# Repeated waits left out of an attention and experts kernel's TensorE program

**Profile.** How to read it: one execution, slowest core, us unless ns; L and a number is a source line. 1 busy time by engine, 2 the same in 40 slices (tenths; PEclk the granted TensorE clock), 3 DMA queues, 4 the chain that set the end, 5 groups by cost and what they waited for, 6 DMA issues and landing times.

```text
span 288.9 us, 6905 instructions
## 1 busy us (share of the span) xinstructions
PE 262.5 (91%) x2307; PEld 115.8 (40%) x2307; DVE 227.5 (79%) x312; ACT 244.4 (85%) x518; POOL 125.8 (44%) x260
## 2 busy tenths in 40 slices
PE   0868599999999999999999998999999999999996
PEld 0534355434344233334343443445523233433454
DVE  3663978999999999998999999995799898033342
ACT  1589876988999999999999998986689989898941
POOL 8386657363458418951135335246005414035020
PEclk9999889999999999999999999999999999999999
DMA  7537074110307103407371001023000300131307
GB/s 238 168 74 138 14 125 110 40 20 2 75 1 111 23 0 77 109 15 120 86 172 41 2 3 37 3 57 73 1 3 16 97 3 0 41 72 19 75 18 166
DMA packets 49106, 17.67 MB, mean 61 GB/s; under 512 B 43120, under 2 KB 48560, under 8 KB 49072
## 3 DMA queue, kind: packets, MB, share of 16 engines
q1 hardware_dynamic: 48384, 16.43, 26.8%
q10 hardware_dynamic: 688, 0.79, 0.8%
HBM read 4.46 MB, written 2.10 MB: 23 GB/s over the span
## 4 chain that ended last, share of the span: by engine, by line
PE 64%; DVE 12%; issue 8%; ACT 6%; POOL 5%; DMA 4%; POOLq 0%; SPq 0%; ACTq 0%
PE ps L808 18%; PE ps L790 13%; DVE PM L657 11%; PE ps L775 10%; PE ps L749 6%; PE ps L827 4%; ACT PR L543 3%; PE ps L848 3%; DMA HT<-HB 3%; PE ps L817 2%; PE ps L767 2%; PE ps L846 2%; PE ps L739 2%; DMA STACKS<-MIXED 1%; PE ps L835 1%
## 5 line engine op out<-in xcount | busy, mean ns | idle before, releaser
L543 ACT ACTIVATE PR<-ps,SCALE 128x512 f32<-128x512 f32 (+1 forms) x320 | 182.5, 654 | 15.7 <-PE ps L790 13.5
L657 DVE TENSOR_REDUCE PM<-ps 128x8 f32<-128x1024 f32 x144 | 167.8, 1218 | 9.0 <-PE ps L775 7.7
L453 POOL TENSOR_SCALAR_AFFINE_SELECT PR<-PR 128x512 f32<-128x512 f32 x64 | 39.8, 635 | 94.7 <-ACT PR L543 94.7
L808 PE MATMUL ps<-PR,VA 128*32 128x512 f32 (+3 forms) x768 | 78.1, 495 | 0.5 <-ACT OA L550 0.5
L790 PE MATMUL ps<-STACKS 64*128 64x512 f16 (+3 forms) x384 | 75.2, 327 | 2.9 <-ACT PR L543 1.4
L775 PE MATMUL ps<-STACKS 64*128 64x128 f16 (+2 forms) x640 | 59.2, 263 | 5.4 <-DVE PM L657 3.7
L790 PEld LDWEIGHTS ps<-STACKS 64*128 64x128 f16 x384 | 24.3, 93 | 57.0 <-ACT PR L543 43.6
L775 PEld LDWEIGHTS ps<-STACKS 64*128 64x128 f16 x640 | 27.1, 95 | 36.7 <-issue 32.1
L468 POOL TENSOR_TENSOR HB<-MIXED,GATE 128x512 bf16<-128x512 f32 x16 | 16.5, 1043 | 30.0 <-DVE MIXED L711 29.6
L808 PEld LDWEIGHTS ps<-PR,VA 128*32 128x32 f32 x768 | 17.0, 108 | 25.9 <-issue 21.1
L749 PE MATMUL ps<-WP,XT 128*128 128x392 f32 x64 | 25.7, 536 | 1.6 <-ACT XT L489 1.6
(11 more groups left out here) (92 smaller groups left out, 234.0 us busy)
## 6 DMA issues: line engine op xcount, KB each, us to landing
X<-x SPq DMA_DIRECT2D x8, 256.0 KB, 6.3
out<-X SPq DMA_DIRECT2D x16, 128.0 KB, 1.9
MIXED<-w SPq DMA_DIRECT2D x3, 512.0 KB, 3.8
STACKS<-MT SPq DMA_DIRECT2D x64, 2.0 KB
WP<-w_proj ACTq DMA_DIRECT2D x1, 392.0 KB, 4.3
WO<-wo ACTq DMA_DIRECT2D x1, 256.0 KB, 6.2
STACKS<-MIXED SPq DMA_TRANSPOSE x16, 3.6
MT<-MPW SPq DMA_TRANSPOSE x16, 2.5
```

What stands on the lines that cost most here:

```text
L453: mask = g.affine_select(out=blk, in_=blk, compare_op=ALU.is_ge, fill=0.0, base=0, pattern=[[0, GRP], [1, P]], channel_multiplier=-1)
L543: a.activation(PR[:, k % RING, j, 0:width], bank(step)[:, 0:width], ACT.Exp, scale=SCALE[:]).then_inc(s_exp, 1)
L657: v_.tensor_reduce(spots, two_banks(step).rearrange("p h (a s n) -> p h a s n", a=2, n=P), AX.X, ALU.max).then_inc(m_max, 1)
L808: mm = t_.matmul(o_bank[VW * j:VW * (j + 1), CHUNK - width:CHUNK], VA[:, b * KVH + grp, kb, :], PR[:, n % RING, j, at:at + width], start=i ...
```

**Starting point.**

- median of 3 runs: 290.84 us (290.82 to 291.76)
- profiled execution, first to last instruction: 288.9 us
- its own time beside the span: not recorded; the runs' median is 1.9 us above the span
- TensorE busy (multiplications): 262.5 us, 91%
- ScalarE busy: 244.4 us, 85%
- VectorE busy: 227.5 us, 79%
- GpSimd busy: 125.8 us, 44%

**Reference program.**

```python
q, k, v = heads of xn @ wq, xn @ wk, xn @ wv     # 16 query heads, 4 key heads, 16 wide
q, k = apply_rope(q), apply_rope(k)
attn = softmax(where(later key, -inf, q k^T / 4))
attention = (attn @ v) @ wo
...
scores = xn @ router_w.T; top 2 of 8 experts, softmax over the two
experts = sum over the two: score * (silu(xn @ w1[e]) * (xn @ w3[e])) @ w2[e]
```

**Patch.**

`after` remembers, for each engine and semaphore, the highest count that it has waited for, and leaves out a wait for no more than that. TensorE's waits in `bank_free`, for the stacks, for the values, for the experts' and the output's inputs go through it now. A product whose slot is masked waits for `masked` alone; the others wait for `s_exp` through `after`. A plain `wait_ge` neither looks at the record nor adds to it.

```diff
+        seen = {}
+
         def after(eng, s, count):
 
-            if count > 0:
+            if count > seen.get((id(eng), id(s)), 0):
                 eng.wait_ge(s, count)
+                seen[id(eng), id(s)] = count
...
             (kind, n), _ = before
-            nc.tensor.wait_ge(READ_OUT[kind], n + 1)
+            after(nc.tensor, READ_OUT[kind], n + 1)
...
-                    pe.wait_ge(stacked[0], 16 * ((tiles + 1) // 2))
+                    after(pe, stacked[0], 16 * ((tiles + 1) // 2))
                     after(pe, stacked[1], 16 * (tiles // 2))
...
-                    pe.wait_ge(s_exp, (n + 1) * GRP)
                     if i < DIAGONAL:
                         pe.wait_ge(masked, DIAGONAL * o + i + 1)
+                    else:
+                        after(pe, s_exp, (n + 1) * GRP)
                     if i == 0:
 
-                        pe.wait_ge(v_spread if b else v_taken, (c + 1) * CQ)
+                        after(pe, v_spread if b else v_taken, (c + 1) * CQ)
...
-                    pe.wait_ge(xb_sb, n + 1)
+                    after(pe, xb_sb, n + 1)
                     bank_free(step)
...
-                    pe.wait_ge(o_norm, (b * CHUNKS + i // CQ + 1) * KVH)
+                    after(pe, o_norm, (b * CHUNKS + i // CQ + 1) * KVH)
                     bank_free(step)
...
                     pe.wait_ge(a_sb, n + 1)
-                    pe.wait_ge(h_turned[n % 2], 16 * (n // 2 + 1))
+                    after(pe, h_turned[n % 2], 16 * (n // 2 + 1))
```

**Effect.** The kernel now needs 0.99% less time.

| | before | after |
|---|---|---|
| median of 4 runs each, same chip | 291.23 us (290.82 to 291.76) | 288.63 us (287.69 to 289.12) |
| ratio | | 0.9901 (95%: 0.9874 to 0.9927) |
| profiled execution, span | 288.9 us | 286.6 us (own time 288.36) |
| separate waits on TensorE, all lines | 479 | 110 |

The kernel is faster by 2.6 us, or 1.0%; 3.8 us were forecast. A second run of the changed kernel, with the experiments, gave 288.22 us and a ratio of 0.9902 (0.9883 to 0.9922).

What follows compares the result with a forecast made beforehand. TensorE, VectorE and ScalarE were taken to share the bound from 56 to 176 us, TensorE alone to 260. Gains of 0.3, 1.0, 1.0 and 1.5 sum to 3.8 us: 290.84 becomes 287.0 us, range 284.4 to 290.2.

Steps and rivals of the forecast that it cites:

- The mechanism and its price: Maxima steps waiting for their bank: fewer separate wait instructions, start 0.05 instead of 0.24 us after the reduction, gaining 0.19 each.
- The steps that are late because of separate instructions: On TensorE, 52 of 144 maxima steps plus three experts and flat steps, late by 7.8 us in all.
- the fourth rival: At bound maxima steps the remaining wait stays a separate instruction: 1.9 us gained, 288.9 us; chance 0.02.
- What was put at nothing: Products waiting for masks alone (at most 2.9 us) and ScalarE's repeated waits (at most 3.9) were taken as 0, hidden.
- The clock doesn't fall behind 56 us: TensorE's clock falling again behind 56 us would refute the forecast; a rival ending slower through clock falls had chance 0.04.
- What of it comes back: Sizing by stretch of how much lateness on the chain of waits becomes gain: 3.8 us in all.
- the 5.4 us on the chain: Part of the 7.8 us of TensorE lateness lying on the chain of waits that ended last.
- The first stretch: 56 to 116 us: 1.0 of 1.8 us gained, under VectorE's 1.24 us of idle time.
- The second: 116 to 176 us: 1.0 of 1.4 us gained, ScalarE, the least idle engine, having 2.0 us idle.
- The third: 176 to 260 us: 1.5 of 1.7 us gained, TensorE alone at its limit.
- The head: Before 56 us: 0.3 of 0.5 us gained, since it also waits for transfers and ScalarE.
- What would be late next: After the gain, VectorE's reduction is late next from 56 to 116 us, ScalarE's exponential from 116 to 176 us.

Runs made afterwards that it cites:

- the bank first: Changed kernel with both stack waits back in each maxima step, written behind the bank's wait, which rides on the weight load: 289.06 us, 0.9918 of the kernel before.
- all but the maxima: Changed kernel with its maxima steps put back to their four waits: 291.3 us, 0.9997 of the kernel before.
- quicker exponentials: Exponentials from the 19th product on over half their columns, in the kernel before (0.9962) and the changed kernel (0.9827); also called half the exponentials.
- half the reductions: VectorE's reductions taken over half of the keys, in the kernel before (0.9908) and in the changed kernel (0.9893).
- six waits: Kernel before with each maxima step's two bank waits written twice, so three separate instructions instead of two: 293.51 us, 1.0094.

**Why the prediction came out as it did.**

**The mechanism and its price held.** 479 separate instructions became 110 (forecast 476 to 107), and those at the line that the banks' waits share with others 102, where under 100 were forecast for the banks. 0.24 became 0.05 in the chain; by single steps the gain is 0.20 us where 0.19 was forecast. The order of the waits alone moves it between 57 and 146 ns. The steps that are late because of separate instructions were summed to 7.8 us; 8.27 were won. That the two are so near is in part luck. The prediction let a maxima step begin only when the scores step ahead of it had passed its columns, 0.22 us; 15 steps that began sooner than that, and so had nothing to win by this reading, won 1.8 us, and some of them begin 0.00 us behind the scores step now.

Two of the prediction's sums are off, without weight for the forecast: 7.8 less 5.4 leaves 2.4, not 2.5, and the chance of the fourth rival, whose 288.9 us lies within the forecast's range, is counted in the 0.70 already.

The prediction weighed a rule of the Trainium skill (page "TensorE: Matmul & The Clock Gate", section "Step-by-step: what each phase is for") by which weight loads are pulled ahead of running multiplications; from it the prediction drew that the waits would be over early and the gain nothing. The runs agree with that only where the step has something later to wait for: a running product (1.0 us with four waits or with one), or its own reduction, as with the bank first. A separate instruction that holds, and each one behind it, is paid with 0.10 us, and so is a met one right behind a weight load that was itself held. The Trainium skill's page "Perfetto Trace Analysis", section "Identifying Dependency Chains", says that an instruction that waits for several engines may have EventSemaphore instructions ahead of it with the additional conditions; the trace agrees (479 and 110), and the order of the waits decides which condition is additional.

**What was put at nothing was nothing within what can be told.** The products' masks and ScalarE's repeated waits: 0.9997 for all but the maxima, 0.6 us either way. The distance from an output product to the step behind it stays at 1.0 us (208.52 to 209.51 in the timeline above). The clock doesn't fall behind 56 us; its one fall lies at 34 to 40 us now, and costs the same.

The windows after around it, to be read beside the earlier trace rows:

```profile
34.00:36.00 2.00, 1.27 (x12) 0.66 (x12) 2.00 (x3) 1.58 (x4) 1.92 (x6) 0.92 0.00 0
36.00:38.00 2.00, 2.00 (x21) 1.38 (x22) 1.20 (x3) 2.00 (x7) 2.00 (x5) 0.50 1.33 73
38.00:40.00 2.00, 2.00 (x14) 1.18 (x10) 2.00 (x2) 0.05 (x1) 0.70 (x5) 0.73 0.72 158
```

With the lower level, 1.2 GHz, at one half of the upper, have 3.4 us at it; here 0.3 + 2.0 + 1.1 = 3.4.

**The step that was off is "What of it comes back".** It left 3.8 of the 5.4 us on the chain; 2.7 were kept in the profiles, 2.6 in the medians. The first stretch is right in its number (1.0 and 1.03), but by luck: 4.21 us were won there, not 1.8, and what was to limit it, VectorE's idle time, does not (see below). The second was sized by ScalarE's idle 2.0 us, of which 1.0 was taken; 0.65 came, since those 2.0 us are not free for the taking: a scores step behind a maxima step waits for its exponential (the pair of timelines at 139 us), and with quicker exponentials the stretch keeps 1.34. The third was called TensorE's alone, and 1.5 of 1.7 us taken; 1.56 were won there and 0.53 came back, 0.28 of it at scores steps. With quicker exponentials it keeps no more (1.09), so what binds that stretch beside TensorE stays open. The head was to give 0.3: nothing of it is seen, not even when the later rise of the clock that is told below is taken off.

What would be late next was named as VectorE's reduction in the first stretch. This did not hold: with half the reductions the changed kernel reaches maxima step 69 only 0.06 us sooner, counted from the first scores step (1.09 us ahead of the kernel before, instead of 1.03), though VectorE was busy for 59.31 of 60 us there.

**The waits for TensorE** fell as forecast: ScalarE's for scores from 13.5 to 12.0 us, 1.0 of it from 176 us on, VectorE's for maxima from 7.7 to 7.4.

**Head and tail** of the two profiles differ mostly for reasons that the change has no part in. The last 0.42 us, behind the last untwisted step, are won by every kernel of this study, those with the program of the kernel before too, so that it was the profiled execution before that lost them. Most of the head's 0.88 us is lost from 11 to 17 us, where no wait was taken out; TensorE's timelines before and after:

```profile
10.77 5.73 PE L749 MATMUL ps<-WP,XT 128*128 128x392 f32 x12
```

```profile
10.79 6.38 PE L752 MATMUL ps<-WP,XT 128*128 128x392 f32 x12
```

Behind these the next step starts at 16.55 us before and 0.67 us later after (0.81 in the second profile of the changed kernel). Three experiments have the code of the kernel before up to the first maxima step at 29 us. There the same step is 0.04 us late with half the exponentials, 0.45 with half the reductions, and 1.13 with six waits. So executions of one code differ by more than what the change seems to lose here. What differs is when TensorE's clock rises. The weight loads of these multiplications before:

```profile
13.55 0.33 PEld L749 LDWEIGHTS ps<-WP,XT 128*128 128x128 f32 x1 [0.32 <-issue]
14.03 1.84 PEld L749 LDWEIGHTS ps<-WP,XT 128*128 128x128 f32 x6 [0.15 <-issue]
```

And after:

```profile
14.87 0.34 PEld L752 LDWEIGHTS ps<-WP,XT 128*128 128x128 f32 x1 [0.32 <-issue]
15.36 1.18 PEld L752 LDWEIGHTS ps<-WP,XT 128*128 128x128 f32 x4 [0.15 <-issue]
```

Up to these rows the multiplications begin 0.65 us apart, behind them 0.33: a factor of two, as between 1.2 and 2.4 GHz. The trace's list of granted clocks has its first entry, full speed, just there, at 13.85 us before and 15.19 after (a stretch ahead of it shows as 1.00 in the windows, as nothing is listed for it). 1.34 us more at half speed cost 0.67 us, which is what the next step is late by. In the three experiments the entry comes at 13.93, 14.74 and 16.13 us; half of the distance to 13.85 is 0.04, 0.45 and 1.14 us. So this part of the head's loss is the clock's, not the change's. Where the other 0.2 us are lost stays open.

**What to carry to other kernels.**

Read the chain for short "issue" pieces between an engine's end and the step that waits for it: a distance of 0.14, 0.24 or 0.35 us instead of 0.05 says that the wait that ends last stands in a separate instruction. Writing it first kept as much here as taking the others out (2.73 and 2.71 us in the profiles), but for the few steps that were turned around in the changed kernel it gave nothing. Look also at steps right behind one that was held: they pay 0.10 us for each separate instruction, met or not. Multiply by the steps that are late, and then ask of each what the next step on that engine waits for: here two thirds came back at once, because TensorE's next wait was for another engine. An experiment that relieves one engine at a time, with the change and without it, shows which of them takes it.

**What the runs showed that I had not expected.**

A separate instruction costs 0.10 us, though its record is 51 ns: behind a reduction from the one that holds on, and behind a weight load that was held even when its own conditions were met long before. It costs nothing where the step waits longer for something else (57 ns behind the reduction with a met one, 57 without). And how little a nearly full engine can matter: 43 us less work on ScalarE, 85% busy, gave the kernel before 0.8 us, and VectorE with 59.31 of 60 us busy held up its stretch by 0.06 (the changed kernel with half the reductions).
